# Slot 0's squared norms through the text's Gram matrix, and another order of the bulk loads

## What was changed

For slot 0 the text in `text[:, 0]` is replaced by the Gram matrix of its words, in a form that is upper triangular (off-diagonal block doubled), so the product's second half has 141 columns and not 269; `norm2` is then the product of that result with the softmax rows, summed by VectorE. The rows get a third buffer, in the place of layer 3's weights. ScalarE copies slot 0's image scores and the 13 columns; GpSimd copies the Gram matrix into the ring's other places. For slots 1 to 3 the maxima over the image words are taken in one reduction per group of heads. The order of SP's loads and stores is changed.

```diff
-    "filling": dict(K=[1], Q=[2], NORM=[0], V=[7]),
+    "filling": dict(K=[1], Q=[2], NORM=[0], G=[6], V=[7]),
...
-    return [5] if 0 <= s < B else [6, 5, 3, 2] if s == SLOTS else [5, 6] if s < 0 else [6, 5]
+    return [5] if 0 <= s < B else [5, 6, 2, 3] if s == SLOTS else [5, 6]
...
+        last_weights = sb("last_weights", [P, 2, len(SEGS[-1]) * 2 * C])
...
-        rows = shared[:].rearrange("p (j q h t) -> p j q h t", j=2, q=QT, h=4)
+        quad_rows = QT * 4 * T
+        rows = [x.rearrange("p (q h t) -> p q h t", q=QT, h=4)
+                for x in (shared[:, 0:quad_rows], shared[:, quad_rows:2 * quad_rows],
+                          last_weights[:].rearrange("p i x -> p (i x)")[:, 0:quad_rows])]
...
+                if s == NL - 2:
+                    sp.wait_ge(y_copied, H * QT)
...
-            sp.wait_ge(text_zeroed, 1)
-            load_text(0)
             load(identb[:], "identb", loaded_late)
             load(spatial[:], "spatial", loaded_late)
             first_to_stack()
-            for b in range(2, B):
+            load_ctx(sp, 2)
+            load_x(sp, 2)
+            keys_to_stack(1)
+            queries_to_stack(1)
+            load_text(1)
+            for b in range(3, B):
                 load_ctx(sp, b)
                 load_x(sp, b)
             load(bo[:], "bo", loaded_late)
             load(ipmask[:], "ipmask", loaded_late)
             load(wvip[:], "wvip", loaded_w[0])
             load(wo[:], "wo", loaded_wo)
-            keys_to_stack(1)
-            queries_to_stack(1)
+            keys_to_stack(2)
+            queries_to_stack(2)
             sp.dma_start(wq[:, 1:NL], t["wq"][:, 1:NL]).then_inc(loaded_wq[1], 16)
             load_later(0)
-            load_text(1)
-            keys_to_stack(2)
-            queries_to_stack(2)
...
                     for c in range(KT):
-                        ins = mm(out[:, 0:E + COLS], probs[:, n % 8, c, qt * P:(qt + 1) * P],
-                                 text[:, batch(s) % 2, n % RING, c, 0:E + COLS], start=(c == 0), stop=(c == KT - 1))
+                        first = 0 if s else c * P
+                        ins = mm(out[:, first:E + COLS], probs[:, n % 8, c, qt * P:(qt + 1) * P],
+                                 text[:, batch(s) % 2, n % RING, c, first:E + COLS], start=(c == 0), stop=(c == KT - 1))
...
+                elif kind == "G":
+                    out = begin(key)
+                    for c in range(KT):
+                        for e in range(2):
+                            ins = mm(out[:, c * T + c * P:(c + 1) * T], ctxT[:, e, b * T + c * P:b * T + (c + 1) * P],
+                                     ctxT[:, e, b * T + c * P:(b + 1) * T], start=(e == 0), stop=(e == 1))
...
-                if j >= 2:
-                    act.wait_ge(st_full, st_count(0, 4 * (j - 2) + 3))
+                copy(s_ip[:, 0, qt].rearrange("p (s e) n -> p s e n", e=2)[:, 2 * j:2 * j + 2, half, :],
+                     source[:].rearrange("p (s t) -> p s t", s=2)[:, :, T - NIP0:T])
+                if j >= 3:
+                    act.wait_ge(y_copied, (4 * (j - 3) + half + 3) * QT)
...
+                    if s == 0:
+                        copy(taken_out[:, qt, h], bank[TEXT_BANKS[m % len(TEXT_BANKS)]][:, E:E + COLS]).then_inc(y_squared, 1)
+                        continue
                     nc.scalar.activation(y, y, ACT.Square, accum_out=norm2[:, s % 2, qt, h:h + 1]).then_inc(y_squared, 1)
...
+                elif kind == "G":
+                    act.wait_ge(hop_full, n + 1)
+                    act.wait_ge(text_zeroed, 1)
+                    for c in range(KT):
+                        for k in range(c, KT):
+                            words = P - NIP0 * c
+                            ins = copy(text[0:words, 0, 0, c, k * P:(k + 1) * P],
+                                       src[0:words, c * T + k * P:c * T + (k + 1) * P], 2.0 if k > c else None)
+                    ins.then_inc(hop_taken[hb], 1)
...
-                mark(nc.vector.tensor_reduce(raw, src[:, :, 0:SEGS[0][0][1]], AX.X, ALU.max, negate=True), "row")
-                nc.vector.tensor_copy(s_ip[:, 0, qt].rearrange("p (s e) n -> p s e n", e=2)[:, 2 * j:2 * j + 2, half, :],
-                                      src[:, :, T - NIP0:T]).then_inc(s_free, 1)
-                marked("row")
+                nc.vector.tensor_reduce(raw, src[:, :, 0:SEGS[0][0][1]], AX.X, ALU.max, negate=True).then_inc(s_free, 1)
+                dve.wait_ge(s_free, n + 1)
...
-                runs = {0: [(0, 1), (1, 2)], 1: [(0, 1)], 2: [(0, 1), (1, 2)], 3: [(0, 1), (1, 3), (3, 4)]}[l]
+                runs = {0: [(0, 1)], 1: [(0, 1)], 2: [(0, 1), (1, 2)], 3: [(0, 1), (1, 3), (3, 4)]}[l]
+                    if layer(a) == 0:
+                        heads = slice(2 * j0, 2 * j1)
+                        for qt in range(QT):
+                            image = s_ip[:, batch(a), qt].rearrange("p (s e) n -> p e s n", e=2)[:, :, heads]
+                            most = negmax[:, a % 2, qt, H:2 * H].rearrange("p (e s) -> p e s", e=2)[:, :, heads]
+                            ins = nc.vector.tensor_reduce(most, image, AX.X, ALU.max, negate=True)
+                        link(ins)
...
+                    if s == 0:
+                        words = SEGS[0][0][1]
+                        y = bank[TEXT_BANKS[m % len(TEXT_BANKS)]][:, 0:words]
+                        nc.vector.tensor_tensor_reduce(out=y, in0=y, in1=rows[h // 4 % 3][:, qt, h % 4, 0:words],
+                                                       scale=1.0, scalar=0.0, op0=ALU.mult, op1=ALU.add,
+                                                       accum_out=norm2[:, 0, qt, h:h + 1]).then_inc(y_copied, 1)
+                        continue
...
+                        taken(pool, ("G", 0))
+                        for c in range(KT):
+                            words = P - NIP0 * c
+                            first = text[0:words, 0, 0, c, c * P:E].unsqueeze(1).broadcast_to([words, RING - 1, E - c * P])
+                            ins = nc.gpsimd.tensor_copy(text[0:words, 0, 1:RING, c, c * P:E], first)
+                        ins.then_inc(gram_copied, 1)
```

More of the change, by code:

```diff
@@ L280, in hops @@
         keys["NORM"] = [("NORM", 0)]
+        keys["G"] = [("G", 0)]
         keys["V"] = [("V", 0, 0)]
@@ L442, in program @@
         bo = sb("bo", [HALF, NL, 2])
-        wk = [sb(f"wk{l}", [P, len(SEGS[l]), 2, C]) for l in range(NL)]
-        wv = [None] + [sb(f"wv{l}", [P, len(SEGS[l]), 2, C]) for l in range(1, NL)]
+        wk = [sb(f"wk{l}", [P, len(SEGS[l]), 2, C]) for l in range(NL - 1)]
+        wv = [None] + [sb(f"wv{l}", [P, len(SEGS[l]), 2, C]) for l in range(1, NL - 1)]
+        last_weights = sb("last_weights", [P, 2, len(SEGS[-1]) * 2 * C])
+        for weights, i in ((wk, 0), (wv, 1)):
+            weights.append(last_weights[:, i].rearrange("p (g e c) -> p g e c", g=len(SEGS[-1]), e=2))
         wvip = sb("wvip", [P, 2, C])
@@ L553, in program @@
         rows_ready = sem("rows_ready")
+        gram_copied = sem("gram_copied")
         hop_taken = {i: sem(f"hop{i}_taken") for i in (5, 6, 2, 3)}
@@ L667, in load_text @@
             def load_text(b):
+                if b == 1:
+                    sp.wait_ge(text_zeroed, 1)
                 for c, rows in enumerate((P, P - NIP0)):
@@ L856, in rows_turned @@
                             ins = nc.tensor.transpose(out[:, c * S + qt * P:c * S + (qt + 1) * P],
-                                                      rows[:, h // 4 % 2, qt, h % 4 + i, c * P:(c + 1) * P], ident[:])
+                                                      rows[h // 4 % 3][:, qt, h % 4 + i, c * P:(c + 1) * P], ident[:])
                     ins.then_inc(st_full, 1)
@@ L942, in text_product @@
                 if h == 0:
-                    pe.wait_ge(loaded_text[batch(s) % 2], 32 * (batch(s) // 2 + 1))
+                    if s:
+                        pe.wait_ge(loaded_text[s % 2], 32 * (s // 2 + s % 2))
+                    else:
+                        taken(pe, ("G", 0))
+                if (s, h) == (0, 1):
+                    pe.wait_ge(gram_copied, 1)
                 if n == 0:
@@ L1222, in exponentials_by_row @@
                     h = half + 2 * i
-                    ins = nc.scalar.activation(rows[:, j % 2, qt, h, 0:text_keys], source[:, i * T:i * T + text_keys],
+                    ins = nc.scalar.activation(rows[j % 3][:, qt, h, 0:text_keys], source[:, i * T:i * T + text_keys],
                                                ACT.Exp, bias=row_bias(qt, 4 * j + h), scale=SCALE)
@@ L1359, in hop @@
                     act.wait_ge(hop_full, n + 1)
+                    if b == 0:
+                        act.wait_ge(y_copied, H * QT)
                     if b >= 2:
@@ L1536, in image_stage @@
                     dve.wait_ge(y_copied, (s + 1) * H * QT)
+                    if s == 0:
+                        dve.wait_ge(rows_ready, row_units(QUADS - 1, 3))
```

(5 more changed lines are left out.)

## The computation

```python
probs_t = softmax(q @ k_t * scale)                     # per head, over 252 text words
text_out = probs_t @ v_t
attn_scores = q @ k_ip * scale                         # 4 image tokens
qsem = einsum('bhst,bte->bhse', probs_t, text_ehs)     # 256 features per head and query
qsem = qsem / max(norm(qsem), 1e-12)
sem = einsum('bhse,bne->bhsn', qsem, ip_ehs / norm(ip_ehs))
probs_ip = softmax(attn_scores + 0.5 * sem) * spatial_mask
out = (text_out + probs_ip @ v_ip) @ W_out + b_out + x
```

## The kernel as it stood

| | |
|---|---|
| median of 3 runs | 621.95 us |
| the profiled execution's own time | 623.39 us |
| its span in the profile | 621.6 us, mean granted clock 0.964 |
| TensorE matmul busy | 553.0 us (89%) |
| VectorE busy | 391.8 us (63%) |
| ScalarE busy | 397.2 us (64%) |
| GpSimd busy | 152.9 us (25%) |
| chain that ended last | PE 61%, DVE 21%, ACT 10%, issue 5% |

### Profiler output for the unedited kernel

The page is one execution under the profiler, slowest core; times in us unless marked ns, Lnnn a source line. Parts: engine busy times, 40 slices in busy tenths (PEclk is TensorE's granted clock), DMA queues, the critical chain, the costliest instruction groups (busy, mean ns, idle before and its releaser), DMA issues.

```text
span 621.6 us, 12418 instructions
## 1 busy us (share of the span) xinstructions
PE 553.0 (89%) x4140; PEld 364.8 (59%) x4140; DVE 391.8 (63%) x1585; ACT 397.2 (64%) x1003; POOL 152.9 (25%) x257
## 2 busy tenths in 40 slices
PE   8899989999999999997778868879898899888886
PEld 4667656676777777773444535446555565554544
DVE  4534557665455455437766998987767868778123
ACT  3875646655676568557755778876657766656762
POOL 5213012000200020014344576651311211112111
PEclk9998999999999999996886999899989999999999
DMA  7866244500450040005022141432432524210100
GB/s 201 189 157 176 61 87 102 129 4 21 141 128 8 17 111 7 8 17 116 8 67 62 35 102 56 88 98 67 111 78 71 131 51 111 69 28 12 27 2 21
DMA packets 61260, 46.31 MB, mean 74 GB/s; under 512 B 4482, under 2 KB 59722, under 8 KB 61198
## 3 DMA queue, kind: packets, MB, share of 16 engines
q1 hardware_dynamic: 60334, 44.81, 29.8%
q10 hardware_dynamic: 864, 0.71, 0.5%
HBM read 27.95 MB, written 17.55 MB: 73 GB/s over the span
## 4 chain that ended last, share of the span: by engine, by line
PE 61%; DVE 21%; ACT 10%; issue 5%; POOL 2%; DMA 1%; SPq 0%; DVEq 0%; ACTq 0%
PE bank L958 21%; DVE negmax L1491 8%; PE bank L966 8%; PE bank L871 5%; PE bank L927 5%; PE bank L987 4%; PE bank L1022 4%; ACT probs L1210 4%; PE bank L839 4%; DVE bank L1518 3%; DVE bank L1506 2%; PE bank L934 2%; DVE rest L1632 2%; PE bank L856 1%; PE bank L1058 1%
## 5 line engine op out<-in xcount | busy, mean ns | idle before, releaser
L1491 DVE TENSOR_REDUCE negmax<-bank 128x2 f32<-128x154 f32 (+3 forms) x600 | 187.5, 366 | 19.3 <-PE bank L839 18.7
L1210 ACT ACTIVATE probs<-bank 128x512 f32<-128x512 f32 x260 | 142.9, 595 | 46.8 <-PE bank L871 28.0
L958 PE MATMUL bank<-early_late,probs 128*128 128x269 f32 x640 | 167.7, 405 | 1.9 <-DVE parts_out L1529 1.7
L958 PEld LDWEIGHTS bank<-early_late,probs 128*128 128x128 f32 x640 | 115.9, 191 | 37.5 <-issue 11.0
L1257 ACT ACTIVATE bank<-bank 128x256 f32<-128x256 f32 x160 | 59.6, 373 | 60.9 <-PE bank L958 60.0
L871 PE MATMUL bank<-qstack,kstack 54*128 54x256 bf16 (+1 forms) x600 | 60.8, 280 | 34.2 <-ACT probs L1210 12.9
L871 PEld LDWEIGHTS bank<-qstack,kstack 54*128 54x128 bf16 (+1 forms) x600 | 18.9, 94 | 82.8 <-ACT probs L1210 46.1
L839 PE MATMUL bank<-kstack,qstack 48*128 48x256 bf16 x624 | 64.9, 278 | 2.0 <-issue 1.5
L1835 POOL TENSOR_TENSOR shared<-shared 128x512 f32<-128x512 f32 x40 | 51.4, 1287 | 54.6 <-ACT shared L1186 54.6
L1813 POOL TENSOR_TENSOR early_late<-vals_wide,colscale 128x26 f32<-128x26 f32 x80 | 17.2, 237 | 188.4 <-PE bank L958 184.7
L1529 DVE COPY parts_out<-bank 128x13 f32<-128x13 f32 x160 | 24.4, 167 | 55.1 <-ACT bank L1257 54.3
(11 more groups left out here) (132 smaller groups left out, 762.9 us busy)
## 6 DMA issues: line engine op xcount, KB each, us to landing
kstack<-k_dram SPq DMA_DIRECT2D x32, 240.0 KB
qstack<-q_dram SPq DMA_DIRECT2D x32, 240.0 KB, 4.4
k_dram<-ksplit SPq DMA_DIRECT2D x16, 240.0 KB, 3.8
q_dram<-qsplit SPq DMA_DIRECT2D x16, 240.0 KB, 2.3
k_dram<-ksplit SPq DMA_DIRECT2D x16, 160.0 KB, 2.7
q_dram<-qsplit SPq DMA_DIRECT2D x16, 160.0 KB, 2.0
early_late<-in_text SPq DMA_DIRECT2D x4, 512.0 KB
early_late<-in_text SPq DMA_DIRECT2D x4, 496.0 KB
```

What stands on the lines that cost most here:

```text
L958: ins = mm(out[:, 0:E + COLS], probs[:, n % 8, c, qt * P:(qt + 1) * P], text[:, batch(s) % 2, n % RING, c, 0:E + COLS], start=(c == 0), st ...
L1210: nc.scalar.activation(dst, source, ACT.Exp, scale=SCALE).then_inc(probs_ready, 1)
L1491: return nc.vector.tensor_reduce(dst[:, :, g:z], src[:, :, lo:hi].rearrange("p s (g k) -> p s g k", g=z - g), AX.X, ALU.max, negate=True)
```

## Expected

It took TensorE's chain of text products to bound the kernel until layer 0's slot 0 is through. 9.5 + 3.2 + 1 - 2 - 2 is 9.7 us, so 621.95 becomes about 612.3 us, between 607 and 617.

## Measured

About level: a run takes 0.46% less time than it did.

| | before | after |
|---|---|---|
| median of 20 runs | 624.26 us | 621.13 us |
| ratio, with 95% interval | | 0.9954 (0.9934 to 0.9974) |
| the profiled execution's own time, its span | 623.39, 621.6 us | 622.96, 621.2 us |
| TensorE matmul busy | 553.0 us | 554.3 us |
| VectorE busy | 391.8 us | 401.1 us |

The kernel became faster by about 3 us, where 9.7 us were forecast. More runs moved the time before from 621.95 to 624.26 us, so what counts is the difference.

A forecast was written before the change was run, and what follows sets the result against it.

The forecast's parts named there:

- narrower text products: Slot 0: half of the eight instructions shrink from 269 to 141 columns, saving about 0.48 us a head, 9.5 us for 20.
- sum of products on VectorE: Slot 0: 252 words multiplied and summed where 13 were copied, 0.55 us more a head before bank release; 2 us charged.
- SP's order: Slot 1's stacks go out ahead of most bulk loads, one 1 MB text load is gone; 3.2 us back.
- small pieces: Smaller terms: fewer VectorE reductions for the other slots, perhaps 1 us gained; ScalarE's added copies in the filling, 2 us charged.
- ScalarE's copies: In the filling: eight small copies and three Gram copies, together about 2.4 us against 0.36 us of slack; 2 us charged.
- fewer reductions on VectorE: Slots other than slot 0: dropped small reductions on VectorE give perhaps 1 us.
- TensorE has almost no free time: From about 28 us through layer 0's slot 0, waits run between text products, 2.01 us a head; cutting these shortens the run.
- The hole ahead of slot 1's first scores: TensorE's chain has a 1.50 us hole before slot 1's first scores, expected back as part of 3.2 us.
- the slow product behind it: The text product behind that hole took 3.68 us instead of 2.01; 1.67 us more, expected back within the 3.2 us.
- the release of the text banks through ScalarE and VectorE paces all 20 heads: Slot 0 rival: over 0.6 us a head above TensorE's saving, later start, about 626 us; chance of slower 0.03.

## Looking back

### Why the prediction was wrong

The main cause has two parts of nearly the same size. The narrower text products gave only about half of what they were credited with, 4.86 us of 9.5, and the squared norm's new sum of products on VectorE took that back. With that sum cut to 13 words of 252 (most of the norm is left out), and all else as changed, the text product of slot 3's first head started 5.93 us sooner, and the kernel took 617.66 us against 621.13. The 95% intervals of these two times overlap as ratios to the kernel before, so the sizes rest on the traces. Undoing the narrower products instead cost 3.61 us at the same point, and 5.6 us in the kernel's time. So in the changed kernel the new way to the norm about pays for itself, and the gain that is left is about that of the new order of SP's loads and stores: put into the kernel before alone, that order brings the product forward by 2.73 us, and the whole change by 2.52 us.

Step by step, each as a lead in the start of that product, which lies at 223.24 us before the change:

| step | forecast | measured | from |
|---|---|---|---|
| SP's order | 3.2 | 2.73 | that order alone in the kernel before |
| small pieces: later start, ScalarE's copies, fewer reductions on VectorE, no first text load | +1 and -2 | 0.86 | products wide and sum short, less the row above |
| narrower products | 9.5 | 4.86 | products narrow against wide, both with the sum short |
| sum of products on VectorE | -2 | -5.93 | sum over 252 words against 13, both narrow |
| all | 9.7 | 2.52 | 2.73 + 0.86 + 4.86 - 5.93 |

Each row is a difference of two traces. Two things limit it. The start of slot 0's first text product varies from 27.48 to 28.90 us among the kernels with the new filling, and 0.43 of the 0.86 us is such a difference at the start. And the two large rows depend on the order in which they are taken: with the products left wide, the sum costs 4.68 us and not 5.93, and the narrow products then bring 3.61 us and not 4.86.

- "Between the first heads of slot 0 and its end TensorE has almost no free time, so what is taken from its products shortens the run": this step failed. It nearly held for the kernel as it was, but a round beside it was almost as long: scores, VectorE's maxima, ScalarE's row exponentials, the next scores, for each head anew and with one bank for slot 0's scores and one for slot 1's. A product did fall from 2.01 to 1.58 us, 8.6 us for 20 heads, close to the forecast 0.48 us a head. From head 5 on (counted from 0) the heads came no closer: head 5 to head 15 took 37.3 us after the change and 36.9 us in the kernel before with only the new order. Even with the sum cut to 13 words, a head gained 0.255 us and not 0.43 between head 5 and head 19. There the second half of a product waited for a text bank that VectorE gives back only after slot 1's maximum (0.67 us), ten waits and 3.1 us of the weight loads. The kernel before had these waits too, ten and 3.0 us, and the step left them out. That they are what cut the saving is read from the traces; no kernel without them was run.
- "The sum costs 0.55 us more a head, and some products will wait; 2 us": the duration was right, 0.76 us a head in place of 0.25, but not its price. It was priced as a wait for a text bank alone. TensorE's own waits for that release were 2.4 us, near the 2 us charged, but the sum cost 5.93. It stood in two rounds at once: behind slot 1's maxima and ahead of slot 0's, and in front of the release of a bank. Placed behind the row maxima it lengthened the waits for the release from 2.4 to 14.4 us, and the kernel took 635.57 us; how the 5.93 us divide between the two rounds is not measured. Of the 5.93 us, 4.6 fell between the products of head 5 and head 19 (50.92 against 46.32 us), 1.38 of them as a product at half clock that followed a wait for VectorE; the other 1.5 us came at the change to slot 1, where a VectorE instruction was 0.96 us longer beside GpSimd (see below), less 0.15 at the start.
- "The hole ahead of slot 1's first scores and the slow product behind it are given back, 3.2 us": right, and near in size. Alone in the kernel before, the new order took away both the 1.50 us hole and the 1.67 us of slow product; that kernel's slot 0 started 0.49 us later (28.85 against 28.36 us), and 2.73 us were left. With the old order put back into the changed kernel the hole came back at 1.53 us with half clock behind it.
- "ScalarE's copies in the filling delay the start by 2 us": oversized. The query product started 0.38 us later, which is within what the start varies between traces. VectorE had one copy less for each unit, and ScalarE's exponentials had been waiting for VectorE, so most of the copies would fall into its own idle time; this is read from the traces and was not tried alone.
- "At the worst the release of the text banks through ScalarE and VectorE paces all 20 heads, and the kernel takes 626 us": this path was named, and it was at work in part. It held the second half of the product in about ten heads and not in all, and the kernel took 621.13 us.

How much of the 1.38 us of half clock belongs to the sum and how much to chance stays open: each kernel has one trace, and none of the six experiments' traces has a half clock at that place. If it is chance, the sum cost 4.55 us and undoing the narrower products 4.99 us by the traces; the medians of the runs, 3.5 and 5.6 us, lie on that side.

### What to carry to other kernels

When an engine is busy 96% of a stretch (49.55 us of 51.7 before, heads 5 to 18 of slot 0), look for the second-longest round there before crediting it with a saving: add up, head by head, scores, maxima, exponentials and the release of the bank, and take the smaller of the saving and the distance to that round. Work moved onto an engine at 56% load (28.97 us of 51.7 before) is not free if it stands in such a round; its order against the other work of that engine decides, and here neither order was good. Look into the waits of the weight loads too: the bank waits that cut this saving stand there and not in the list of the matmuls. And weigh the parts of a double change apart: by the trace, the reordered loads alone had the whole gain (2.73 us of 2.52).

### What the runs showed of the hardware

Two multiplications on VectorE, which write `attn` from two tensors in SBUF, took 0.32 us each in the kernel before (104.45 and 104.69 us). With the change the second one took 1.28 us, beside a two-input instruction on GpSimd:

```profile
101.28 1.51 DVE L1596 TENSOR_TENSOR attn<-parts_out,rsum 128x160 f32<-128x160 f32 x2
101.30 1.32 POOL L1885 TENSOR_TENSOR ksplit<-rest,ksplit 80x512 bf16<-80x512 f32 x1 [3.84 <-ACT ksplit L1211]
```

With the sum cut to 13 words both engines meet as well, and nothing is slowed:

```profile
96.32 0.55 DVE L1595 TENSOR_TENSOR attn<-parts_out,rsum 128x160 f32<-128x160 f32 x2
96.60 1.29 POOL L1884 TENSOR_TENSOR ksplit<-rest,ksplit 80x512 bf16<-80x512 f32 x1 [3.59 <-ACT ksplit L1211]
```

The difference is who came first. In the slowed case GpSimd started at 101.30 us, ahead of the second multiplication at 101.52, and the multiplication ended 0.18 us after GpSimd; in the other GpSimd started at 96.60, just behind the second multiplication at 96.56. The first multiplication, which started 0.02 us ahead of GpSimd in the slowed case (101.28 us), kept its 0.32 us. The kernels with the products wide again, with the old order of loads and with the sums behind the maxima, where GpSimd was ahead of the second multiplication, show 1.28, 1.27 and 1.28 us. Those with the short sum and wide products and with only the new order of loads, where it was behind, show 0.32. The slowed instruction is 0.96 us longer and lies on the chain at the change to slot 1. The Trainium skill, page "SBUF — State Buffer", section "Who interferes with whom", says that a VectorE instruction with two SBUF inputs contends with a GpSimd instruction that reads SBUF, and that the order of issue decides which of the two blocks. These traces agree in both: the slowed multiplication ended 0.18 us behind GpSimd's instruction, and only where it had come second.

The second thing not expected is that a 3.4 us stretch of half clock did not vanish with the hole that preceded it (granted clock 0.50, the 1.2 GHz level, from 47.7 to 50.9 us before) but came again behind another wait at 85.6 us (0.50 from 85.7 to 88.9 us after). Each cost the text product in it 1.4 to 1.7 us. A wait ahead of it does not explain it by itself. The traces of all six experiments have a wait of 1.0 to 1.2 us for VectorE's maximum at the corresponding place, and none has half clock behind it. With the sums behind the maxima TensorE waited 14.4 us for these sums, up to 1.3 us at a time, and had no half clock in slot 0 at all.
